# A decoder layer's second attention: another order of its pieces on TensorE, the residual added on VectorE, slots and gates on GpSimd

## The diff under test

In the second attention alone: on TensorE the last unit's values move into the next step, behind its first pair; the projection stands behind pair 2 in one block without the identity matmul of the residual; unit 0 stands behind pair 3, unit 1 and the turn of x behind pair 5, the logits behind pair 6; in a unit, two chunks of values stand together. VectorE adds the residual to the projection (`add_up`, into `total` in SBUF, from which the statistics and the norm now read). GpSimd computes the gates' columns and the slots from `place`; the region's offset is folded into the initial counts. ScalarE copies the turned maxima ahead of the last pair's exponentials instead of behind them, and takes spread, norm and turn one or two pairs later, the gates' exponential behind the last pair.

```diff
 # TensorE
                 def weigh_between(st, g):
-                    for c in range(chunks):
-                        weigh(st, g, c)
-                        if c < 2:
-                            more_maxima()
+                    more_maxima()
+                    weigh(st, g, 0)
+                    weigh(st, g, 1)
+                    more_maxima()
+                    weigh(st, g, 2)
+                    more_maxima()
...
+                def weigh_last(st):
+                    for c in range(chunks):
+                        weigh(st, UNITS - 1, c)
...
                     if pair == 0:
-                        for t in range(TT):
-                            for a in range(PAIRS):
-                                tail(project, st, t, a)
-                                if cross:
-                                    more_maxima()
-                                    if a == 0:
-                                        more_maxima()
-                    if pair == 2:
+                        more_maxima()
+                        tail(weigh_last, st)
+                        more_maxima()
+                        more_maxima()
+                    if pair == 2:
+                        more_maxima()
+                        for t in range(TT):
+                            for a in range(PAIRS):
+                                tail(project, st, t, a)
+                        more_maxima()
+                    if pair == 3:
                         weigh_between(st, 0)
-                    if pair == 4:
-                        then(tail, turn_x, st)
+                    if pair == 5:
+                        tail(turn_x, st)
                         weigh_between(st, 1)
-                        then(tail, logits if cross else project_q, st)
...
+                    if pair == 6:
+                        then(tail, logits, st)
...
+                if st.before(B - 1):
+                    turn_maxima(nxt)
+                weigh_between(st, 2)
+                then(tail, ranks, st)
 # the projection
-                    nc.tensor.matmul(m0[:, t * C:(t + 1) * C], ident, resid[:, st.par, t], start=True, stop=False)
...
 # ScalarE
+                    if pair == 7 and st.before(B - 1):
                         drain_maxima(Step(st.s + 1, 1 - st.par, st.half + st.par, st.low + 1, st.high + 1))
...
                     probabilities(st, pair)
-                    if pair == 1:
+                    if pair == 3:
                         tail(spread, st)
-                    if pair == 3:
+                    if pair == 4:
                         tail(norm, st)
-                    if pair == 4:
+                    if pair == 5:
                         tail(drain_x, st)
...
+                tail(gates, st)
 # VectorE
+            def add_up(st):
+                dve.wait_ge(resid_ready, st.s + 1)
+                if st.since(1):
+                    dve.wait_ge(xn_ready, st.s)
+                dve.wait_ge(op_filled, st.s + 1)
+                nc.vector.tensor_tensor(total[:].rearrange("p t n -> p (t n)"), m0[:],
+                                        resid[:, st.par].rearrange("p t n -> p (t n)"), ALU.add
+                                        ).then_inc(total_ready, 1)
...
+                due = [(4, tail, turn_out, st, 3), (5, tail, invert, st, 3), (6, tail, divide, st, 3),
+                       (6, tail, turn_back, st, 3),
+                       (10, tail, add_up, st), (11, tail, statistics, st), (12, tail, collect, st),
+                       (14, tail, refine, st, 0), (15, tail, refine, st, 1), (15, turn_out, st, 0),
+                       (16, tail, refine, st, 2), (16, invert, st, 0), (17, tail, refine, st, 3),
+                       (17, tail, refine, st, 4), (18, divide, st, 0),
+                       (22, turn_out, st, 1), (23, invert, st, 1), (24, divide, st, 1), (24, turn_back, st, 1),
+                       (25, tail, choose, st, 0), (26, tail, choose, st, 1), (27, tail, choose, st, 2),
+                       (28, tail, choose, st, 3), (29, tail, choose, st, 4), (29, tail, choose, st, 5),
+                       (30, turn_out, st, 2), (31, invert, st, 2), (31, tail, weights, st, 0),
+                       (31, tail, assign, st, 0), (32, divide, st, 2), (32, tail, weights, st, 1),
+                       (32, tail, assign, st, 1)]
 # GpSimd, ahead of the scatter
+                chain.link(nc.gpsimd.tensor_copy(xn[:, st.par, :, AT_EXPERT], idxf[:, :, 0]))
+                chain.link(nc.gpsimd.tensor_tensor(xn[:, st.par, :, AT_GATE], egap[:], gate[:], ALU.mult))
+                chain.link(nc.gpsimd.tensor_tensor(xn[:, st.par, :, AT_MORE], gate[:], xn[:, st.par, :, AT_GATE],
+                                                   ALU.subtract))
+                pool.wait_ge(place_ready, st.s + 1)
+                alone(pool)
+                for t in range(TT):
+                    chain.link(nc.gpsimd.tensor_tensor(pick[:, 2 * t:2 * t + 2], hot[:, 2 * t:2 * t + 2],
+                                                       place[:, t:t + 1].to_broadcast([P, 2, NE]), ALU.mult))
+                for n in (4, 2, 1):
+                    chain.link(nc.gpsimd.tensor_tensor(pick[:, :, 0:n], pick[:, :, 0:n], pick[:, :, n:2 * n], ALU.add),
+                               apart=(n == 1))
+                nc.gpsimd.tensor_copy(slot[:, st.par], pick[:, :, 0:1]).then_inc(row_ready, 1)
```

More of the change, by code:

```diff
@@ L961, in _, with second_attention @@
                 low(batch(B - 1), b)
-def attention(nc, hbm, kept, cross):
+def second_attention(nc, hbm, kept):
     fp32, bf16, i32, u32 = mybir.dt.float32, mybir.dt.bfloat16, mybir.dt.int32, mybir.dt.uint32
     ALU, ACT, AX = mybir.AluOpType, mybir.ActivationFunctionType, mybir.AxisListType
[L974 to L980, removed]
+    x_out, wide, tiles, chunks, sms = hbm["x2"], TT * N, H * TT, TT + 1, 3
     ctx = ExitStack()
@@ L994, in attention @@
         pm = sb("pm", [P, 2, HU, wide])
-        pt = sb("pt", [NCTX, 2, HU, N]) if cross else None
+        pt = sb("pt", [NCTX, 2, HU, N])
         nm = sb("nm", [P, 2, H, TT])
@@ L1003, in attention @@
         on = sb("on", [P, PAIRS, N])
-        wp = kept["wp2" if cross else "wp1"]
-        bias = kept["bp2" if cross else "bp1"]
+        wp, bias = kept["wp2"], kept["bp2"]
+        total = sb("total", [P, TT, C])
         stats = sb("stats", [P, TT, 6])
@@ L1011, in attention @@
         shift = sb("shift", [P, 2, TT])
-        xn = sb("xn", [P, 2, TT, CX if cross else C])
+        xn = sb("xn", [P, 2, TT, CX])
         xnT = sb("xnT", [P, KT, N])
@@ new lines, in second_attention @@
+        rw, rb, trib, onesb, iota4 = (kept[n] for n in ("rw", "rb", "trib", "onesb", "iota4"))
+        logit = sb("logit", [P, TT, NE])
+        top = sb("top", [P, TT, 8])
+        topi = sb("topi", [P, TT, 8], u32)
+        idxf = sb("idxf", [P, TT, 2])
+        hot = sb("hot", [P, TT * 2, NE])
+        hotb = sb("hotb", [P, TT, NE], bf16)
+        gap = sb("gap", [P, TT])
+        egap = sb("egap", [P, TT])
+        oneg = sb("oneg", [P, TT])
+        gate = sb("gate", [P, TT])
+        place = sb("place", [P, TT, NE])
@@ L1047, in attention @@
+        pick = sb("pick", [P, TT * 2, NE])
+        slot = sb("slot", [P, 2, TT * 2, 1], u32)
+        base = kept["count"]
+        over = sb("over", [P, NE, LEVELS])
+        filled = sb("filled", [P, NE])
+        below = sb("below", [P, NE, NE])
+        ends = sb("ends", [P, NE])
+        skip = sb("skip", [P, NE])
+        past = sb("past", [P, NTILE, NE])
+        past2 = sb("past2", [1, NTILE, NE])
+        rowf = sb("rowf", [1, NTILE])
         st_bank = [bank(f"st{i}") for i in range(2)]
@@ L1052, in attention @@
         m0 = bank("m0")
[L1053 to L1058, removed]
+        rk_at = TT * NE
+        qk_loaded, rest_loaded = kept["qk_loaded2"], kept["rest_loaded2"]
         nm_loaded = [sem(f"nm_loaded{i}") for i in range(2)]
@@ L1070, in attention @@
         x_stored = [sem(f"x_stored{i}") for i in range(2)]
[L1071 to L1082, removed]
+        lg_filled, lg_drained = sem("lg_filled"), sem("lg_drained")
+        hot_ready, rk_filled, rk_drained = sem("hot_ready"), sem("rk_filled"), sem("rk_drained")
+        gap_ready, egap_ready, gate_ready = sem("gap_ready"), sem("egap_ready"), sem("gate_ready")
+        place_ready, row_ready = sem("place_ready"), sem("row_ready")
+        scattered = [sem(f"scattered{i}") for i in range(2)]
+        zeros_set, tail_ready, padded = sem("zeros_set"), sem("tail_ready"), sem("padded")
         block = ctx.enter_context(nc.Block())
@@ L1091, in following_maximum @@
         def following_maximum(body, st, n):
[L1094 to L1097, removed]
+            if n < tiles - AHEAD and st.before(B - 1):
+                body(Step(st.s + 1, 1 - st.par, st.half + st.par, st.low + 1, st.high + 1), AHEAD + n)
+            if tiles - AHEAD <= n < tiles and st.before(B - 2):
```

(178 more changed lines are left out.)

199 lines of the change are left out of this document (35 added, 164 removed).

## The program it belongs to

```python
x = _layernorm(x + _L0_attn_ref(x, ...))             # banded self attention
x = _layernorm(x + _L0_xattn_ref(x, ctx_2048, ...))  # the stage that is changed
x = _layernorm(x + _L0_ffn_ref(x, ...))              # 8 experts, top 2

def _L0_xattn_ref(x, context, w_qkv, w_proj, b_proj):
    ...
    k = jnp.concatenate([extra_k, k], axis=2)        # 77 context keys and the 256 own
    v = jnp.concatenate([extra_v, v], axis=2)
    attn = jnp.einsum('bhnd,bhmd->bhnm', q * scale, k).astype(jnp.float32)
    attn = jax.nn.softmax(attn, axis=-1).astype(dtype)
    out = jnp.einsum('bhnm,bhmd->bhnd', attn, v)
    out = out.transpose(0, 2, 1, 3).reshape(B, N, C)
    return out @ w_proj.T + b_proj

# ffn: the routing is computed in the second attention's tail
logits = jnp.einsum('bth,eh->bte', x, router_w) + router_b
topv, topi = jax.lax.top_k(logits, TOP_K)
gates = jax.nn.softmax(topv, axis=-1)
```

## Baseline

| what | value |
|---|---|
| median of three runs | 1678.91 us |
| profiled execution, its own time | 1682.08 us |
| its span, mean granted TensorE clock | 1680.3 us, 0.953 |
| whole span, busy: PE, DVE, ACT, POOL | 1487.4, 1099.3, 824.0, 902.8 us |
| 720 to 760 us (second attention), busy of 40 us: PE, DVE, ACT, POOL | 37.77, 31.25, 23.55, 8.39 us |
| the same stretch: granted clock, DMA share | 1.00, 0.49 |

### One profiled run, no edit

One profiled execution on the slowest core, in us unless ns is written; L12 is line 12 of the kernel. 1 busy time (PEld: TensorE's weight loads), 2 busy tenths in 40 slices (PEclk: granted clock), 3 DMA queues, 4 the chain that ended last, 5 costly groups with the idle time before them and its releaser, 6 DMA issues. The chain is left out here.

```text
span 1680.3 us, 39982 instructions
## 1 busy us (share of the span) xinstructions
PE 1487.4 (89%) x13020; PEld 1216.3 (72%) x13020; DVE 1099.3 (65%) x2623; ACT 824.0 (49%) x1599; POOL 902.8 (54%) x1026
## 2 busy tenths in 40 slices
PE   4699999999779899999998399999999999999990
PEld 3477777777534444454545399999999999999990
DVE  3366676676456778787785566757666675766744
ACT  2244444444325464554555355555555555655545
POOL 4244444434210212122222489898998989889980
PEclk8799999999867999999999699999999999999995
DMA  6256676565913644444541466666756566665545
GB/s 168 67 131 141 137 159 137 135 148 136 201 27 87 185 123 127 113 134 112 131 112 45 155 242 191 232 206 207 231 186 240 187 233 204 210 227 175 188 113 207
DMA packets 190409, 268.30 MB, mean 160 GB/s; under 512 B 36016, under 2 KB 164224, under 8 KB 175360
## 3 DMA queue, kind: packets, MB, share of 16 engines
q1 hardware_dynamic: 174192, 246.23, 49.6%
q0 software_dynamic: 14304, 18.75, 5.4%
q10 hardware_dynamic: 1840, 2.41, 0.5%
HBM read 188.70 MB, written 52.65 MB: 144 GB/s over the span
## 5 line engine op out<-in xcount | busy, mean ns | idle before, releaser
L1550 DVE TENSOR_REDUCE c_nm<-c_sm 128x1 f32<-128x333 f32 x512 | 242.0, 490 | 81.7 <-PE c_sm L1204 78.1
L2126 POOL TENSOR_TENSOR e_wd<-wd_raw,e_wd 128x512 fp32r<-128x512 f32 x156 | 238.1, 1526 | 12.7
L2071 DVE TENSOR_TENSOR e_h<-e_u,e_silu 128x512 f32<-128x512 f32 x156 | 106.3, 681 | 206.1 <-PE e_u L1981 206.0
L1451 ACT ACTIVATE c_pm<-c_st 128x512 f32<-128x512 f32 x256 | 139.7, 598 | 197.6 <-PE c_st L1226 197.2
L2051 DVE TENSOR_TENSOR gu_lo<-gu_raw,gu_hi 128x1024 fp32r<-128x1024 f32 x156 | 197.9, 1270 | 32.7 <-ACT gu_hi L2009 32.7
L2009 ACT CAST gu_hi<-gu_raw 128x1024 fp32r<-128x1024 f32 x156 | 163.4, 1049 | 78.4 <-PE e_u L1981 52.2
L1994 PE MATMUL e_y<-e_wd,e_h_hi 128*128 128x256 f32 x624 | 178.8, 287 | 0.8 <-POOL e_wd L2126 0.8
L1979 PE MATMUL e_g<-e_x_hi,gu_hi 128*128 128x256 f32 x624 | 175.1, 281 | 3.8 <-DVE e_h L2071 2.3
L2112 POOL DMA_INDIRECT scratch_sum<-e_y,e_home x78 | 155.2, 1989 | 41.4 <-issue 25.3
L1996 PE MATMUL e_y<-e_wd,e_h_lo 128*128 128x256 f32 x624 | 176.2, 282 | 0.0
L1995 PE MATMUL e_y<-e_wd,e_h_hi 128*128 128x256 f32 x624 | 175.7, 282 | 0.0
(11 more groups left out here) (210 smaller groups left out, 4102.9 us busy)
## 6 DMA issues: line engine op xcount, KB each, us to landing
gu_raw<-in_wg SPq DMA_DIRECT2D x39, 1024.0 KB, 6.9
gu_raw<-in_wu SPq DMA_DIRECT2D x39, 1024.0 KB, 9.5
wd_raw<-in_wd SPq DMA_DIRECT2D x39, 1024.0 KB, 4.7
qs<-b_own SPq DMA_DIRECT2D x192, 64.0 KB, 2.5
ks<-b_own SPq DMA_DIRECT2D x192, 64.0 KB, 2.8
e_xs<-scratch_xs SPq DMA_DIRECT2D x39, 260.0 KB, 8.2
ks<-scratch_k SPq DMA_DIRECT2D x32, 249.8 KB, 3.9
scratch_q<-b_planes SPq DMA_DIRECT2D x16, 384.0 KB, 2.9
```

The lines of the kernel that those rows point to most:

```text
L1550: nc.vector.reduce_max(nm[:, st.par, n // TT, n % TT:n % TT + 1], sm_bank[n % sms][:, 0:NK], AX.X, negate=True).then_inc(sm_drained, 1)
L2126: nc.gpsimd.tensor_tensor(wd[:, st.par, cut, 1], wd_raw[:, cut], wd[:, st.par, cut, 0], ALU.subtract).then_inc(wd_split, 1)
```

## Timing with the edit

The edit saved 1.4% of the run time.

The changed kernel takes 1657.92 us (median of four runs, 1656.08 to 1661.85), the kernel before beside it 1677.7 us: ratio 0.9859, 95% interval 0.9835 to 0.9883. The gain is 19.8 us between the medians and 26.0 us between the two profiled spans (1680.3 and 1654.3 us): the profiled execution of the kernel after is the fastest of its four (1656.08 us), that of the kernel before, 1682.08 us, is slower than all four of before. What follows from the profiles is to be held against 26.0 us.

What follows compares the result with a forecast made beforehand. TensorE, busy 37.77 of 40 us, was taken as the bound. Savings of 3.9 us a step, less about 1 and 0.6, left 2.3 x 15 = 35 us, less about 4: 31 us, so 1648 us, 8 in 10 between 1628 and 1668.

Steps and rivals of the forecast that it cites:

- the drain: Behind the 15 steps: GpSimd's chain and the last unit were to take about 4 us off the gain.
- the projection no longer stops TensorE until the last unit's values are turned: On TensorE ahead of the projection: the wait for the last unit's values, 0.75 us a step, was counted as saved.
- The residual on VectorE: Beside the projection's matmuls on TensorE: the residual's matmuls go, saving about 0.9 us of issue per step.
- Fewer alternations of bfloat16 and float32: On TensorE: 18 float32 stretches a step become about 10, each alternation costing about 0.28 us, saving 2.2 us.
- What was given back: Between turned maxima and the next step's scores: about 1 us a step returns as a wait.
- VectorE's pace: VectorE's maxima must keep pace with a shorter step, near 21 of 24 us; 0.6 us taken off for that.

## Afterwards

### Why the time lay in the range and the sum behind it was still wrong

- **Outcome.** Forecast were 1648 us, 1628 to 1668, and a gain of 31 us; measured are 1657.92 us and 19.8 us. The direction and the range held. The sum took 2.3 us a step; all 15 steps together gave 1.69 in the profiles, an undisturbed one 1.83. The profiled pair stands 26.0 us apart, 6 us more than the medians. The range, 20 us to either side, took a miss of 10 us, and two errors partly cancelled: the steps gave some 9 us less than forecast, and the 4 us put down for the drain were not lost. So the range held in part by luck.
- **The main cause: the projection no longer stops TensorE until the last unit's values are turned.** Before, that wait took 0.86 us a step (7.7 us in 9 steps). With the projection alone moved one pair of heads later in the old kernel, the step fell from 26.68 to 25.78 us, and the kernel took 1668.70 us against 1681.09 us at its side (ratio 0.9906, interval 0.9875 to 0.9937). With VectorE's turn of these values so late in the new kernel that the projection waited 1.0 us again, the step rose by 1.05 us. The forecast had this at 0.75 us a step: right, a little small.
- **The residual on VectorE: right, a little large.** Forecast 0.9 us; with the identity matmuls back on TensorE the step was 0.65 us longer, and the kernel's median 4.4 us longer.
- **Fewer alternations of bfloat16 and float32: the step that failed.** It was the largest term, 2.2 us for eight alternations at 0.28. In the traces a step has 17 float32 stretches before and 10 after, so seven went. With five of them put back the step was only 0.05 us longer: over four whole steps TensorE was busy 0.81 us more a step, 0.16 us for each alternation, but idle 0.73 us less. A merged float32 block leaves VectorE without maxima, which it reduces one by one (11.6 us idle ahead of the sum in ten steps, 4.6 with the block split), and behind the block TensorE's weight loads wait for the PSUM banks that VectorE frees (33.1 against 23.2 us) and its matmuls for keys (5.0 against 0.2 us). The forecast took its 0.28 us from a unit of values inside a step and one at the stage's end where no maxima were left to make, and charged every alternation with it, although in the steps VectorE paces the maxima too.
- **What was given back: right for one wait, silent on the other.** About 1 us a step for the transfer of the maxima was forecast, from 1.19 us that the weight load waited there before (the matmul behind it only 0.73); the trace after shows 1.03. Not forecast were 0.56 us a step for the keys. Three issues of the maxima take 1.77 us of the queue that also loads the keys; with one transfer in their place the keys' wait was gone and the kernel took 1643.21 us, though the maxima's wait itself only fell to 0.80 us. For these small transfers, which SyncE issues, the trace has 1.8 us from issue to landing. The Trainium skill, "DMA: Bandwidth & Descriptors", section "Anatomy of one DMA — SWDGE (gpsimd) path", puts some 2 us of fixed cost on each DMA of GpSimd's path, most of it until the last byte is confirmed. The trace's figure, for another path, is near it.
- **VectorE's pace: right in kind.** The forecast took 0.6 us a step off for it, with VectorE busy 21 of 24 us. The maxima matmuls now wait 3.6 us in ten steps for banks that VectorE frees; before, no such wait shows. Operations like those that went to GpSimd, run again on VectorE, made the step 0.34 us longer: a small part of the gain, and not its source.
- **The drain: wrong by its whole size, 4 us.** From the last copy of the maxima to the end it took 783.9 us before and 783.6 after. That holds the last step too; from the end of the last projection on it is 755.6 and 755.5 us, so GpSimd's longer chain costs nothing that shows.
- **What was left out: disturbed steps.** In one step the maxima waited 3.63 us for keys, whose loads were issued on SyncE's queue behind the first expert's 3 MB, and TensorE's granted clock was 0.51 of full, its lower level (1.2 of 2.4 GHz), for the 12 us after. Three stretches of the kernel after, the 3.63 us wait in the first (length, then busy time of TensorE's matmuls, of its weight loads, VectorE, ScalarE and GpSimd, then clock, DMA share and GB/s):

```profile
560.00:564.00 4.00, 1.07 (x6) 0.96 (x6) 1.01 (x3) 0.27 (x2) 1.04 (x5) 0.76 0.35 110
564.00:576.00 12.00, 12.00 (x80) 6.22 (x83) 6.74 (x29) 4.15 (x9) 1.67 (x9) 0.51 0.33 78
576.00:580.00 4.00, 3.47 (x32) 1.78 (x25) 3.11 (x10) 2.85 (x6) 2.60 (x4) 1.00 0.15 53
```

That step took 30.2 us and the next 27.0; two later ones took 26.4 us instead of 24.85, with the clock at the lower level for some 3.5 us in one of them (0.52 of full from 698.5 to 702 us). The kernel before lost time to a low clock too, in other steps (0.50 of full from 512 to 528 us). The first four steps together fell from 112.6 to 104.8 us, about as much a step as the steady ones; the other eleven fell by 1.60 us each. What the low clock takes from the total was not separated.

- **The parts together.** In whole undisturbed steps TensorE's busy time fell from 24.86 to 22.27 us a step, and its idle time rose from 1.84 to 2.58 us (the ends of matmuls are modelled). Four steps of the kernel after, then five of the kernel before, in the columns of the fence above:

```profile
594.84:694.20 99.36, 89.06 (x813) 52.91 (x812) 81.35 (x287) 59.18 (x125) 32.40 (x76) 1.00 0.51 131
```

```profile
603.00:736.50 133.50, 124.28 (x1036) 65.84 (x1035) 106.17 (x390) 71.30 (x157) 31.52 (x50) 1.00 0.46 122
```

So new waits, of the scores for the transfer and of the maxima for keys and banks, more than took the place of the old one; the step is shorter because TensorE has 2.59 us less to do, of which 0.73 us came back as idle time. The moved projection (0.90), the residual (0.65) and VectorE's relief (0.34) add to 1.89 us against 1.83 measured. They were measured in two different kernels, and this sum counts neither the new waits nor the alternations, which stand against each other; so it is a check and no proof. The order of the pieces as a whole was not undone in one run, and two of the seven alternations were never put back.

### What to carry to other kernels

A saving on a nearly full engine counts only where no other engine paces it. Here the long blocks that saved TensorE 0.81 us a step left VectorE without work, and 0.73 us came back as waits, while a plain wait of 0.86 us came off whole. Read a cost per switch between two places where the partner engine has work, not against the stage's end. And when a step gets shorter, look at the queue that feeds it: three small transfers ahead of larger loads made the maxima wait 0.56 us a step for keys, and one transfer in their place took that wait away.

### What the runs showed of the hardware that was not expected

- Three transfers of 8 KB, issued in 1.77 us, let the scores start 3.18 us after the first issue; one of 24 KB, issued in 0.76 us, 2.95 us. Merging freed the queue for the next load 1.01 us earlier and let the scores start only 0.23 us earlier.
- TensorE's granted clock fell to 0.51 of full, the lower of its two levels, after the 3.63 us wait for keys. In the kernel after it also fell, to 0.52 in 698.5 to 702 us, behind a wait of the scores of 1.03 us, while waits as long in other steps left it at 1.00 (one of 1.02 us ends at 672.92 us, and the clock reads 1.00 from 669 to 694 us). What made the difference is open.
